# Two cross-attention layers on one core: loads in another order, bias rows, weight copies and a normalisation at other places

## The chip, the cores and the metric

One core of a Trainium2 chip runs the whole kernel. The metric is the device time of one launch in microseconds (us); smaller is better.

## The reference, cut to what matters

Two layers follow one another, on 8 batches of 256 queries (width 128) and a context of 512 rows (width 64) that both layers share.

```python
# layer 0 (softmax over the queries, then a layer norm)
q = x @ Wq0 + bq0;  k = c @ Wk0 + bk0;  v = c @ Wv0 + bv0
w = softmax(q @ k.T / sqrt(128), over the 256 queries)
x0 = w @ v + x
y  = (x0 - mean(x0)) * rsqrt(var(x0) + 1e-6) * gamma + beta
# layer 1 (softmax over the context)
Q = y @ Wq1 + bq1;  K = c @ Wk1 + bk1;  V = c @ Wv1 + bv1
out = y + softmax(Q @ K.T / sqrt(128), over the context) @ V @ Wo + bo
```

## The kernel before

The work goes batch by batch through a software pipeline written out by hand. Each engine has one loop over an index `i`; in one pass it runs steps of several batches, each step offset by a fixed number (`if_batch(step, i - 4)` runs the step for batch i - 4 if there is one). The order of the calls in the loop body is the order in which the engine executes, and every step begins with waits on counting semaphores that other engines raise. No planner is at work: the order on each engine is that of the text.

The steps of one batch b, in words. TensorE (PE): `mm_g0` (L382) makes folded queries g0; `mm_s0(b, h)` (L411, L412) two score halves of layer 0 with the context as weights, which needs `cT_ready >= b + 1`, so the low halves of the context of batch b; `mm_rT` (L511) and `mm_y` (L523) weighted sums; `mm_ynT` (L425) a transpose of the normalised rows; `mm_g1` (L432) folded queries of layer 1; `mm_s1(b, n)` (L445, L446) scores of layer 1; `mm_w1T` (L459), `mm_r1T` (L477), `mm_out` (L535) the rest of layer 1.

VectorE (DVE): `max0` (L759), `max1` (L792) row maxima; `low_g0` (L747), `low_g1` (L752) low halves of the folded queries; `repeat_g1` (L853) a copy of the high half; `copy_rT` (L849); `add_x` (L786); `variance` (L774, L777) the statistics of batch b; `norm(b, 0)` (L834) the normalisation of one half of the rows; `invert_z0` (L766); `scale_weights` (L731, L732), `scale_bias` (L736, L737) and `add_bias_rows` (L741, L742) once each; `round_cT_h1` (L843) and, for batch 0, `round_cT_hl` (L839).

ScalarE (ACT): `round_g0` (L611), `repeat_g0` (L663), `exp0` (L619, L621), `exp1` (L639), `round_g1` (L631), `copy_ynT` (L669), `norm(b, 1)` (L654) the other half of the rows, `round_cT_hl` (L659) for batches 1 to 5, and `copy_weights` (L597, L598) once.

GpSimd (POOL): `divide_ctx(b, h)` (L273), `invert_std(b)` (L283 to L289), `residual1(b)` (L298, L302), `low_cT(b)` (L264) the low half of the context, and once `shift_bc` (L334), the sum of two rows of the residual load. In its pass i it runs `divide_ctx(i, 0)`, `invert_std(i - 2)`, `divide_ctx(i, 1)`, `residual1(i - 4)`, `low_cT(i + 2)`, and behind these what stands under `if i == ...`. It also issues two casting DMAs (L311 in pass 2, L315 in pass 3) for the context of batches 6 and 7.

SyncE (SP) issues all other loads in a fixed order without a wait, and then the stores as the outputs come.

Three rules of the code bear on the steps below. `add_bias_rows` on VectorE adds `shift_bc` to a product in PSUM and so begins with a wait for GpSimd's `shift_bc_ready`; it runs in VectorE's pass 5. `repeat_g0(b)` on ScalarE waits for `low_g0(b)` on VectorE, and `mm_s0(b, ...)` waits for `repeat_g0(b)`. `mm_s1(0, n)` overwrites the PSUM banks in which the prepared products lie, and so waits until `copy_weights` and `add_bias_rows` have read them.

Of the kernel before, what the change touches and what calls it, by code (L numbers as in the profile page):

```python
# [56 lines left out]
EARLY = 6  # L57
FP = 1

LOADS = [(0, 1), (1, 2), (2, 3), (3, 4), (4, 6), (6, 8)]  # L60


def build(nc, xT, xr, ctxT, ctx, packA, packB, wv0, residual, out):
    es = ExitStack()
    with es:
# [150 lines left out]
        @block.sync  # L216
        def _(sp):
            sp.dma_start(pa[:, :], packA).then_inc(pa_in, 16)
            sp.dma_start(xT_sb[:, 0:T], xT[:, 0:T]).then_inc(x_in[0], 16)


            def load_scores(n):
                lo, hi = LOADS[n]
                sp.dma_start(xT_sb[:, lo * T:hi * T], xT[:, lo * T:hi * T]).then_inc(x_in[n], 16)
                sp.dma_start(ctxT_sb[0:L, lo * M:hi * M], ctxT[:, lo * M:hi * M]).then_inc(cT_in[n], 16)

            def load_values(n):
                lo, hi = LOADS[n]
                sp.dma_start(ctx_sb[:, lo:hi], ctx[:, lo:hi]).then_inc(c_in[n], 16)
                sp.dma_start(x_sb[:, lo:hi], xr[:, lo:hi]).then_inc(xr_in[n], 16)  # L230

            load_scores(1)
            load_values(0)
            load_scores(2)
            sp.dma_start(wv0_sb[:, :], wv0).then_inc(small_in, 16)
            load_values(1)
            sp.dma_start(pb[:, :], packB).then_inc(pb_in, 16)
            load_scores(3)
            sp.dma_start(res_sb[:, :, :], residual).then_inc(res_in, 16)
            load_values(2)  # L240
            load_scores(4)
            load_values(3)
            load_scores(5)
            load_values(4)
            load_values(5)
            for b in range(B - 1):
                sp.wait_ge(o_ready, b + 1)
                sp.dma_start(out[b].rearrange("(n p) e -> p n e", p=P), o_sb[:, b % 2]).then_inc(stored[b % 2], 16)
            sp.wait_ge(o_7_ready[1], 1)
            sp.dma_start(out[B - 1, P:T], o_sb[:, 1, 1]).then_inc(stored[1], 16)  # L250
            sp.wait_ge(stored[0], 16 * B // 2)
            sp.wait_ge(stored[1], 16 * B // 2)
            sp.wait_ge(stored_last, 16)

        @block.gpsimd
        def _(pool):
            def low_cT(b):

                if b < EARLY:
                    pool.wait_ge(cT_r1, b + 1)  # L260
                else:
                    pool.wait_ge(cT_h1_cast[load_of(b)], 16)
                pool.wait_ge(cT_in[load_of(b)], 16)
                pool.tensor_tensor(cT_hl[0:L, b], ctxT_sb[0:L, b * M:(b + 1) * M], cT_h1[0:L, b].bitcast(F32), ALU.subtract).then_inc(cT_ready, 1)  # L264

            def divide_ctx(b, h):

                pool.wait_ge(rz0_ready[h], b + 1)
                if b >= 2:
                    pool.wait_ge(rT_mm[h], b - 1)  # L270
                pool.wait_ge(c_in[load_of(b)], 16)
                tiles = slice(2 * h, 2 * h + 2)
                pool.tensor_tensor(ctxz[:, b % 2, tiles], ctx_sb[:, b, tiles],  # L273
                                   rz0[:, b % 2, tiles, None].to_broadcast([P, 2, LA]), ALU.mult).then_inc(ctxz_ready[h], 1)

            def invert_std(b):

                i = b % 2
                pool.wait_ge(mv_ready, NT * (b + 1))
                if b >= 2:  # L280
                    for n in range(NT):
                        pool.wait_ge(yn_ready[n], b - 1)
                pool.tensor_scalar(var_eps[:, i], mv[:, i, :, 1], EPS, 1.0, ALU.add, ALU.mult).then_inc(vareps_ready, 1)  # L283
                pool.tensor_scalar(nmean[:, i], mv[:, i, :, 0], -1.0, 0.0, ALU.mult, ALU.add).then_inc(nmean_ready, 1)
                pool.wait_ge(vareps_ready, b + 1)
                pool.tensor_tensor(rstd[:, i], var_eps[:, i], halves[:, :], ALU.pow).then_inc(rstd_ready, 1)
                pool.wait_ge(nmean_ready, b + 1)
                pool.wait_ge(rstd_ready, b + 1)
                pool.tensor_tensor(shift[:, i], nmean[:, i], rstd[:, i], ALU.mult).then_inc(shift_ready, 1)  # L289

            def residual1(b):

                i = b % 2
                if b == 0:
                    pool.wait_ge(prep_dve, ADDED)
                for n in range(NT):
                    pool.wait_ge(yn_ready[n], b + 1)
                pool.tensor_tensor(x1g[:, i], yn[:, i], gamma_bc[:, None, :].to_broadcast([P, NT, E]), ALU.mult).then_inc(x1g_ready, 1)  # L298
                pool.wait_ge(x1g_ready, b + 1)
                if b >= 2:  # L300
                    pool.wait_ge(o_ready, b - 1)
                pool.tensor_tensor(x1b[:, i], x1g[:, i], bias_bc[:, None, :].to_broadcast([P, NT, E]), ALU.add).then_inc(x1b_ready, 1)  # L302

            def if_batch(step, b, *half):
                if 0 <= b < B:
                    step(b, *half)


            def cast_cT_h1(n):
                lo, hi = LOADS[n]  # L310
                pool.dma_start(cT_h1[0:L, lo:hi], ctxT[:, lo * M:hi * M].rearrange("l (b m) -> l b m", m=M)).then_inc(cT_h1_cast[n], 16)  # L311

            def cast_cT_hl(n):
                lo, hi = LOADS[n]
                pool.dma_start(cT_hl[L:2 * L, lo:hi], ctxT[:, lo * M:hi * M].rearrange("l (b m) -> l b m", m=M)).then_inc(cT_hl_cast[n], 16)  # L315

            pool.memset(ident[:, :], 0.0).then_inc(ident_ready, 1)
            pool.wait_ge(ident_ready, 1)
            pool.affine_select(out=ident[:, :], in_=ident[:, :], compare_op=ALU.not_equal, fill=1.0, base=0,
                               pattern=[[-1, P]], channel_multiplier=1).then_inc(ident_ready, 1)  # L320
            pool.memset(halves[:, :], -0.5).then_inc(consts_ready, 1)
            pool.wait_ge(consts_ready, 1)
            pool.memset(cT_h1[L:R, 3:8].bitcast(F32), 1.0).then_inc(bias_rows_late, 1)
            pool.memset(cT_h1[L:R, 0:1].bitcast(F32), 1.0).then_inc(bias_rows_late, 1)
            pool.wait_ge(bias_rows_late, 2)
            for i in range(-4, B + 5):
                if_batch(divide_ctx, i, 0)
                if_batch(invert_std, i - 2)
                if_batch(divide_ctx, i, 1)
                if_batch(residual1, i - 4)  # L330
                if_batch(low_cT, i + 2)
                if i == 1:
                    pool.wait_ge(res_in, 16)
                    pool.tensor_tensor(shift_bc[:, :], res_sb[:, 1], res_sb[:, 2], ALU.add).then_inc(shift_bc_ready, 1)  # L334
                if i == 2:
                    cast_cT_h1(5)
                if i == 3:
                    cast_cT_hl(5)

        @block.tensor  # L340
        def _(pe):
# [92 lines left out]
            def mm_s1(b, n):  # L434
                pe.wait_ge(g1_ready, b + 1)
                if b == 0:
                    pe.wait_ge(prep_act, 3)
                    pe.wait_ge(prep_dve, ADDED)
                if b < FP:
# [147 lines left out]
        def _(act):  # L587
# [7 lines left out]
            def copy_weights():  # L595
                act.wait_ge(prep_mm, 4)
                a.activation(Wvo[0:L], pWvo, ACT.Copy).then_inc(prep_act, 1)  # L597
                a.activation(Wvo[L:2 * L], pWvo, ACT.Copy).then_inc(prep_act, 1)  # L598
# [88 lines left out]
            for i in range(-3, B + 4):  # L687
                if_batch(norm, i - 2, 1)
                if i == 2:
                    copy_weights()  # L690
                if_batch(round_g0, i + 3)
                if i == -2:
# [9 lines left out]
                if i + 3 > 1:  # L702
                    if_batch(repeat_g0, i + 3)
                if_batch(exp0, i + 2, 1)
                if 2 <= i + 4 < EARLY:
                    round_cT_hl(i + 4)
            copy_r1T_7(1)
            copy_r1T_7(0)
# [4 lines left out]
        def _(dve):  # L713
# [149 lines left out]

            for i in range(-1, B + 6):
                if_batch(repeat_g1, i - 6)
                if_batch(variance, i - 4)
                if i == 5:
                    scale_bias()
                if_batch(copy_rT, i - 3)
                if_batch(norm, i - 5, 0)  # L870
                if_batch(invert_z1, i - 7)
                if_batch(max0, i - 1, 0)
                if_batch(copy_w1T, i - 7)
# [1 line left out]
                if_batch(max1, i - 6, 1)  # L875
                if i < B + 5:
                    if_batch(write_out, i - 8)
                if i > 1:
                    if_batch(low_g0, i)
                if i == 4:  # L880
# [9 lines left out]
                if_batch(add_x, i - 3)  # L890
                if_batch(invert_z0, i - 1, 0)
                if_batch(low_g1, i - 5)
                if i == 5:
                    add_bias_rows()
                if i < 4:
                    if_early(round_cT_h1, i + 1)
                if i == 0:
# [53 lines left out]
```

## Time and profile before

| | us |
|---|---|
| median of 3 runs | 78.06 (77.3 to 81.17) |
| the profiled execution, its own time | 78.09 |
| its span, first to last instruction | 76.2 |
| PE busy | 70.7 (93%) |
| DVE busy | 60.8 (80%) |
| ACT busy | 55.7 (73%) |
| POOL busy | 43.7 (57%) |

The time of the execution is 1.9 us more than its span; that part lies ahead of the first and behind the last instruction. A busy share is a mean over the whole span. The engine that sets the time can be another one in each stretch, and the chain of waits, which is followed back from the last instruction, tells which.

### The profile page before, as it was taken

The numbers are of one execution on the slowest core, as the hardware profiler recorded it, in microseconds if no ns is written. First come the engines' busy times: TensorE is split into PE (matmuls) and PEld (weight loads), VectorE is DVE, ScalarE is ACT, GpSimd is POOL, SyncE is SP. The second block draws the span as 40 slices with busy tenths as digits, with TensorE's granted clock in tenths as the row PEclk, the third lists the DMA queues.
The fourth block names the chain that finished last, engine by engine and source line by source line (L and its number), as shares of the span: only waits on it lengthen the run. The fifth ranks groups of instructions, "written<-read, shape, count | busy, mean of one in ns | idle before, by whom it ended". The sixth has DMA issues, their size and how long they took to land.

```text
span 76.2 us, 1721 instructions
## 1 busy us (share of the span) xinstructions
PE 70.7 (93%) x434; PEld 51.7 (68%) x434; DVE 60.8 (80%) x180; ACT 55.7 (73%) x161; POOL 43.7 (57%) x84
## 2 busy tenths in 40 slices
PE   4999789999989969999999999999999989999970
PEld 3757474978758638688569947856976758486940
DVE  4456868599988899999968995976988988797640
ACT  3316899999999967999995987475278694939420
POOL 5938339386998949967964745652830890510200
DMA  0798889999934040000000020020002020100222
GB/s 11 241 256 243 223 245 311 181 266 182 322 101 131 0 138 4 0 0 0 0 0 9 0 69 0 0 69 4 0 14 63 0 73 0 46 23 0 77 69 69
DMA packets 5943, 6.55 MB, mean 86 GB/s; under 512 B 621, under 2 KB 4526, under 8 KB 5934
## 3 DMA queue, kind: packets, MB, share of 16 engines
q1 hardware_dynamic: 5550, 5.72, 28.5%
q0 software_dynamic: 160, 0.52, 2.3%
q10 hardware_dynamic: 224, 0.20, 0.8%
q8 instruction: 4, 0.07, 0.4%
q14 instruction: 5, 0.04, 0.2%
HBM read 5.39 MB, written 1.05 MB: 85 GB/s over the span
## 4 chain that ended last, share of the span: by engine, by line
PE 66%; ACT 16%; DVE 8%; issue 6%; DVEq 0%; ACTq 0%
PE WT L459 10%; PE WT L511 10%; PE bank L477 8%; PE S L445 5%; PE S L446 5%; PE S L347 4%; PE bank L432 4%; ACT w L621 4%; ACT w L619 4%; PE bank L535 4%; ACT g_hh L611 3%; PE bank L382 3%; PE WT L523 3%; ACT cT_hl L659 3%; DVE nmax L759 3%
## 5 line engine op out<-in xcount | busy, mean ns | idle before, releaser
L511 PE MATMUL WT<-w,ctxz 128*65 128x256 f32 x64 | 15.3, 381 | 0.0
L511 PEld LDWEIGHTS WT<-w,ctxz 128*65 128x65 f32 x64 | 8.4, 137 | 5.2 <-issue 1.2
L759 DVE TENSOR_REDUCE nmax<-S 128x2 f32<-128x512 f32 x16 | 10.9, 682 | 1.0 <-PE S L412 0.8
L273 POOL TENSOR_TENSOR ctxz<-ctx_sb,rz 128x130 f32<-128x130 f32 x16 | 7.2, 449 | 7.4 <-DVE rz L766 7.2
L639 ACT ACTIVATE w<-S,nmax 128x512 f32<-128x512 f32 x16 | 11.0, 687 | 0.2 <-DVE nmax L792 0.2
L792 DVE TENSOR_REDUCE nmax<-S 128x1 f32<-128x512 f32 x16 | 10.8, 677 | 0.2 <-PE S L446 0.2
L264 POOL TENSOR_TENSOR cT_hl<-ctxT_sb,cT_h 64x512 fp32r<-64x512 f32 x8 | 10.1, 1264 | 1.6 <-DVE cT_h L843 1.6
L646 ACT ACTIVATE w1T<-WT 128x512 f32<-128x512 f32 x8 | 4.8, 597 | 8.3 <-PE WT L459 8.3
L302 POOL TENSOR_TENSOR x1b<-x1g,bias_bc 128x256 f32<-128x256 f32 x8 | 5.8, 726 | 7.8 <-DVE o_sb L815 7.5
L459 PE MATMUL WT<-ident,w 128*128 128x128 f32 x64 | 9.7, 276 | 0.0
L411 PE MATMUL S<-g_hh,cT_hl 128*128 128x256 f32 x28 | 8.7, 332 | 1.0 <-ACT w L621 0.7
L459 PEld LDWEIGHTS WT<-ident,w 128*128 128x128 f32 x64 | 7.5, 140 | 3.1 <-issue 1.8
L619 ACT ACTIVATE w<-S,nmax 128x256 f32<-128x256 f32 x16 | 7.5, 471 | 0.5 <-DVE nmax L759 0.2
L445 PE MATMUL S<-cT_hl,g_hh 128*128 128x512 f32 x16 | 7.8, 489 | 0.0
L621 ACT ACTIVATE w<-S,nmax 128x256 f32<-128x256 f32 x16 | 7.5, 470 | 0.0
L412 PE MATMUL S<-g_lq,cT_h 97*128 97x256 f32 x28 | 7.3, 282 | 0.0
L411 PEld LDWEIGHTS S<-g_hh,cT_hl 128*128 128x128 f32 x28 | 5.3, 190 | 2.3 <-ACT w L621 1.9
L477 PE MATMUL bank<-w1T,ctx_sb 128*64 128x256 f32 x48 | 6.5, 391 | 0.3 <-issue 0.3
L446 PE MATMUL S<-cT_h,g_lq 97*128 97x512 f32 x16 | 6.4, 398 | 0.0
L283 POOL TENSOR_SCALAR var_eps<-mv 128x2 f32<-128x2 f32 x8 | 1.6, 197 | 7.9 <-DVE mv L777 7.8
L805 DVE COPY w1T<-WT 128x512 f32<-128x512 f32 x8 | 5.4, 677 | 0.8 <-PE WT L459 0.8
L298 POOL TENSOR_TENSOR x1g<-yn,res_sb 128x256 f32<-128x256 f32 x8 | 5.9, 735 | 0.0
(99 smaller groups left out, 165.0 us busy)
## 6 DMA issues: line engine op xcount, KB each, us to landing
out<-o_sb SPq DMA_DIRECT2D x7, 128.0 KB, 1.8
ctx_sb<-in_ctx SPq DMA_DIRECT2D x4, 130.0 KB, 4.0
ctx_sb<-in_ctx SPq DMA_DIRECT2D x2, 260.0 KB, 8.8
xT_sb<-in_xT SPq DMA_DIRECT2D x4, 128.0 KB, 3.6
x_sb<-in_xr SPq DMA_DIRECT2D x4, 128.0 KB, 4.0
xT_sb<-in_xT SPq DMA_DIRECT2D x2, 256.0 KB, 6.8
ctxT_sb<-in_ctxT SPq DMA_DIRECT2D x2, 256.0 KB, 7.8
x_sb<-in_xr SPq DMA_DIRECT2D x2, 256.0 KB, 8.9
```

The costliest lines, as they stand in the source:

```text
L264: pool.tensor_tensor(cT_hl[0:L, b], ctxT_sb[0:L, b * M:(b + 1) * M], cT_h1[0:L, b].bitcast(F32), ALU.subtract).then_inc(cT_ready, 1)
L411: t.matmul(S0[:, c], cT_hl[:, b, c * P:(c + 1) * P], g0_hh[:, b % 2], start=True, stop=False)
L445: t.matmul(S1[:, n], g1_hh[:, b % 2, n * P:(n + 1) * P], cT_hl[:, b], start=True, stop=False)
L446: t.matmul(S1[:, n], g1_lq[:, b % 2, n * P:(n + 1) * P], cT_h1[:, b], start=False, stop=True).then_inc(s1_mm[n], 1)
L459: last = t.transpose(WT[:, n, c], w1[:, b % 2, n, c * P:(c + 1) * P], ident[:, :])
L477: last = t.matmul((R1T_5 if b == 5 else R1T)[half], ctx_sb[:, b, c, 0:L], w1T[:, b % 2, c], start=(c < 2), stop=(c >= 2))
L511: last = t.matmul(RT, ctxz[:, b % 2, c], w0[:, b % 2, c], start=(c == 0), stop=(c == NM - 1))
L619: a.activation(w0[:, b % 2, 2 * h], S0[:, 2 * h], ACT.Exp, bias=nmax0[:, b % 2, 2 * h:2 * h + 1], accum_out=z0[:, b % 2, 2 * h:2 * h + 1])
L621: a.activation(w0[:, b % 2, 2 * h + 1], S0[:, 2 * h + 1], ACT.Exp, bias=nmax0[:, b % 2, 2 * h + 1:2 * h + 2], accum_out=z0[:, b % 2, 2 * h ...
L639: a.activation(w1[:, b % 2, n], S1[:, n], ACT.Exp, bias=nmax1[:, b % 2, n:n + 1], accum_out=z1[:, b % 2, n:n + 1]).then_inc(w1_ready[n], 1)
L759: v.tensor_reduce(nmax0[:, b % 2, 2 * h:2 * h + 2], S0[:, 2 * h:2 * h + 2], AX.X, ALU.max, negate=True).then_inc(nmax0_ready[h], 1)
L792: v.tensor_reduce(nmax1[:, b % 2, n:n + 1], S1[:, n], AX.X, ALU.max, negate=True).then_inc(nmax1_ready[n], 1)
```

## The change

Loads: batches 4 and 5 are loaded by two loads each way in place of one, and SyncE's order is by first use: the transposed inputs of the scores (`load_scores`) go ahead, context and x rows (`load_context`, `load_x`) behind, the residual rows behind the inputs of batch 5. GpSimd adds `shift_bc` in its pass 3 in place of pass 1. ScalarE copies the two weight copies one pass later and rounds the context of batch 5 behind `norm(0, 1)` in place of ahead of it. VectorE runs `norm(b, 0)` for b >= 1 ahead of `variance` and `copy_rT`, and `add_bias_rows` ahead of `low_g0(5)` in place of behind `low_g1(0)`. `mm_s1(0, 1)` no longer waits for the weight copies and the bias rows, `mm_s1(0, 0)` still does.

```diff
-LOADS = [(0, 1), (1, 2), (2, 3), (3, 4), (4, 6), (6, 8)]
+LOADS = [(0, 1), (1, 2), (2, 3), (3, 4), (4, 5), (5, 6), (6, 8)]
@@ SyncE
-            def load_values(n):
+            def load_context(n):
                 lo, hi = LOADS[n]
                 sp.dma_start(ctx_sb[:, lo:hi], ctx[:, lo:hi]).then_inc(c_in[n], 16)
+
+            def load_x(n):
+                lo, hi = LOADS[n]
                 sp.dma_start(x_sb[:, lo:hi], xr[:, lo:hi]).then_inc(xr_in[n], 16)
 
             load_scores(1)
-            load_values(0)
             load_scores(2)
+            load_context(0)
             sp.dma_start(wv0_sb[:, :], wv0).then_inc(small_in, 16)
-            load_values(1)
+            load_scores(3)
+            load_context(1)
+            load_x(0)
             sp.dma_start(pb[:, :], packB).then_inc(pb_in, 16)
-            load_scores(3)
+            load_scores(4)
+            load_context(2)
+            load_x(1)
+            load_scores(5)
             sp.dma_start(res_sb[:, :, :], residual).then_inc(res_in, 16)
-            load_values(2)
-            load_scores(4)
-            load_values(3)
-            load_scores(5)
-            load_values(4)
-            load_values(5)
+            load_context(3)
+            load_x(2)
+            load_context(4)
+            load_x(3)
+            load_scores(6)
+            load_x(4)
+            load_context(5)
+            load_x(5)
+            load_context(6)
+            load_x(6)
@@ GpSimd
                 if_batch(low_cT, i + 2)
-                if i == 1:
+                if i == 3:
                     pool.wait_ge(res_in, 16)
                     pool.tensor_tensor(shift_bc[:, :], res_sb[:, 1], res_sb[:, 2], ALU.add).then_inc(shift_bc_ready, 1)
                 if i == 2:
-                    cast_cT_h1(5)
+                    cast_cT_h1(6)
                 if i == 3:
-                    cast_cT_hl(5)
+                    cast_cT_hl(6)
@@ TensorE, mm_s1
                 if b == 0:
+                    pe.wait_ge(prep_dve, PREPARED)
+                if b == 0 and n == 0:
                     pe.wait_ge(prep_act, 3)
                     pe.wait_ge(prep_dve, ADDED)
@@ ScalarE
                 if i == 2:
+                    round_cT_hl(5)
+                if i == 3:
                     copy_weights()
...
-                if 2 <= i + 4 < EARLY:
+                if 2 <= i + 4 < EARLY - 1:
                     round_cT_hl(i + 4)
@@ VectorE
                 if_batch(repeat_g1, i - 6)
+                if i > 5:
+                    if_batch(norm, i - 5, 0)
                 if_batch(variance, i - 4)
                 if i == 5:
                     scale_bias()
                 if_batch(copy_rT, i - 3)
-                if_batch(norm, i - 5, 0)
+                if i == 5:
+                    norm(0, 0)
...
                     if_batch(write_out, i - 8)
+                if i == 5:
+                    add_bias_rows()
                 if i > 1:
                     if_batch(low_g0, i)
...
                 if_batch(low_g1, i - 5)
-                if i == 5:
-                    add_bias_rows()
```

## Rows read from the trace of the kernel before

**Rows 1.** The page: bytes moved by slice, the chain by engine.

```profile
GB/s 11 241 256 243 223 245 311 181 266 182 322 101 131 0 138 4 0 0 0 0 0 9 0 69 0 0 69 4 0 14 63 0 73 0 46 23 0 77 69 69
...
PE 66%; ACT 16%; DVE 8%; issue 6%; DVEq 0%; ACTq 0%
```

**Rows 2.** The chain in order of time: start us, us, what.

```profile
73.80 0.35 DVE o_sb L825
```

**Rows 3.** Windows of 5 us: length, then busy us of PE, PEld, DVE, ACT, POOL.

```profile
30.00:35.00 5.00, 5.00 (x32) 3.82 (x31) 4.93 (x16) 4.94 (x15) 4.13 (x8) 1.00 0.01 2
```

**Rows 4.** POOL in order of time: start, us, line, operation, idle before.

```profile
9.87 0.50 POOL L273 TENSOR_TENSOR ctxz<-ctx_sb,rz 128x130 f32<-128x130 f32 x1 [1.52 <-DVE rz L766]
...
16.39 0.44 POOL L334 TENSOR_TENSOR shift_bc<-res_sb 128x128 f32<-128x128 f32 x1
...
18.21 0.19 POOL L283 TENSOR_SCALAR var_eps<-mv 128x2 f32<-128x2 f32 x1 [0.44 <-DVE mv L777]
...
24.65 1.26 POOL L264 TENSOR_TENSOR cT_hl<-ctxT_sb,cT_h 64x512 fp32r<-64x512 f32 x1
25.86 0.62 POOL L315 DMA_DIRECT2D cT_hl<-in_ctxT  x1
...
27.91 0.19 POOL L283 TENSOR_SCALAR var_eps<-mv 128x2 f32<-128x2 f32 x1 [0.99 <-DVE mv L777]
...
31.35 1.27 POOL L264 TENSOR_TENSOR cT_hl<-ctxT_sb,cT_h 64x512 fp32r<-64x512 f32 x1
```

**Rows 5.** DVE in order of time, passes 5 and 6.

```profile
23.37 0.15 DVE L766 RECIPROCAL rz<-z 128x2 f32<-128x2 f32 x1
23.86 0.48 DVE L747 SCALAR_TENSOR_TENSOR g_lq<-bank,bg,g_hh 97x256 fp32r<-97x256 f32 x1 [0.35 <-ACT g_hh L611]
...
26.34 0.29 DVE L742 TENSOR_TENSOR bias_bc<-S,shift_bc 64x128 f32<-64x128 f32 x1
26.67 0.41 DVE L853 CAST g_hh<-g_hh 64x256 fp32r<-64x256 f32 x1
...
28.19 0.33 DVE L834 TENSOR_SCALAR yn<-y,mv,rstd 128x128 f32<-128x128 f32 x1
28.44 0.68 DVE L759 TENSOR_REDUCE nmax<-S 128x2 f32<-128x512 f32 x1
```

**Rows 6.** ACT in order of time, passes 2 to 4.

```profile
22.97 0.27 ACT L598 ACTIVATE Wvo<-S 64x128 f32<-64x128 f32 x1
...
25.49 0.41 ACT L663 ACTIVATE g_hh<-g_hh 64x256 fp32r<-64x256 f32 x1
...
29.34 0.47 ACT L619 ACTIVATE w<-S,nmax 128x256 f32<-128x256 f32 x1
...
32.28 0.41 ACT L663 ACTIVATE g_hh<-g_hh 64x256 fp32r<-64x256 f32 x1
```

**Rows 7.** PE in order of time: score products, the transpose of batch 1.

```profile
26.21 0.47 PE L411 MATMUL S<-g_hh,cT_hl 128*128 128x256 f32 x1
...
27.54 0.40 PE L446 MATMUL S<-cT_h,g_lq 97*128 97x512 f32 x1
28.58 0.44 PE L425 MATMUL bank<-ident,yn 128*128 128x128 f32 x2 [0.64 <-DVE yn L834]
...
32.91 0.36 PE L411 MATMUL S<-g_hh,cT_hl 128*128 128x256 f32 x1
```

**Rows 8.** The first context load: SP's issue; then KB each, us to landing.

```profile
2.69 0.58 SPq L229 DMA_DIRECT2D ctx_sb<-in_ctx  x1
...
ctx_sb<-in_ctx SPq DMA_DIRECT2D x1, 130.0 KB, 3.5
```

**Rows 9.** The chain again: the same two products early and late.

```profile
4.68 1.02 PE bank L382 x2
...
33.64 0.43 PE bank L382 x2
```

## The prediction

> **What bounds the kernel now.** I read the chain of waits by engine first: PE has 66% of it, ScalarE 16%, VectorE 8% [rows 1]. In order of time it shows where: ahead of 28.58 us most of its pieces are ScalarE's and VectorE's, and from the transpose of batch 1 at 28.58 to the last two sums at 73.80 it is PE's work with one short gap [rows 2, 7]. So 45.2 us at the end are a fixed amount of PE work, and a change moves the end by as much as it moves the moment from which PE runs without a gap. That is why an edit in the first 33 us counts in full, and one behind them only if PE begins to wait again.
>
> Next the windows: between 30 and 35 us PE is busy 5.00 of 5 us, but VectorE 4.93 and ScalarE 4.94 too [rows 3]. There the two have no spare time in which to catch up: if one of them is made late ahead of 30 us, it is still late when PE needs its result. The engines' own timelines then give the places at which the moved steps run. All diff places but the loads lie between 16 and 30 us.
>
> **The change part by part.**
>
> *The load order.* The bytes are the same, so the stream of loads ends when it did, in the 13th of the 40 slices of 1.9 us [rows 1]; SyncE has four more loads to issue, at up to 0.58 each [rows 8], and the stream is the slower of the two. The load that is pushed back where it is used soonest is the context of batch 0: it was issued at 2.69 and landed 3.5 later, at 6.2 [rows 8]; now 256 KB go ahead of it, about 1.0 us at the 240 to 260 GB/s of these slices [rows 1]. It lands at 7.2; its first use is at 9.87, and that use waited for VectorE's reciprocal [rows 4]. The cover is 2.7 us. If it were gone, GpSimd would be late by what is missing, not by more. The residual rows go back furthest, by some 640 KB or 2.6 us, but their use moves from 16.39 to 25.86 [rows 4]. The inputs of the scores come earlier, but none of their users behind batch 1 waited for a load, and the loads of batches 0 and 1 keep their place. Cost 0; bounds -0.3 and +0.3, a third of a microsecond being what one reshuffled load of 130 KB could move.
>
> *The sum shift_bc, and the bias rows that wait for it.* This is the step that decides. VectorE now runs the two additions of `add_bias_rows` ahead of `low_g0(5)`, that is behind the reciprocal at 23.37, so from about 23.5 [rows 5]. They wait for `shift_bc`, and that stands in GpSimd's pass 3, behind `low_cT(5)`, which runs from 24.65 for 1.26; the next instruction of GpSimd starts at 25.86 [rows 4]. GpSimd cannot be there sooner: its last idle time ahead of this is the one at 18.21, where it waits for VectorE's statistics of batch 0 [rows 4], which the change doesn't move; the 0.44 that `shift_bc` took at 16.39 [rows 4] is saved ahead of that idle time and so only makes it longer. So `shift_bc` is ready at 25.86 + 0.44 = 26.30 and VectorE stands still for 26.30 - 23.5 = 2.8 us.
>
> What is queued behind: the two additions (start to start 0.33 each by the second of them, 26.34 to 26.67 [rows 5]) end at 26.30 + 0.66 = 26.96, so `low_g0(5)` starts at 26.96 in place of 23.86: 3.1 late [rows 5]. The additions are then missing behind `low_g1(0)`, 0.65 back. From `repeat_g1(0)` (26.67 before) on, VectorE is 2.45 late [rows 5].
>
> Who waits for that. ScalarE's `repeat_g0(5)` ran at 25.49 and now at 26.96 + 0.48 = 27.45 [rows 5, 6]. `max0(5, 0)` goes from 28.44 to 30.9 and ends 0.68 later, so the exponentials of batch 5 start at 31.6 in place of 29.34: ScalarE is 2.25 late, and its `repeat_g0(6)`, at 32.28 before, ends at 32.28 + 2.25 + 0.41 = 34.95 [rows 5, 6]. GpSimd waits for the statistics of batch 2 (its 0.99 idle at 27.91); these are 2.45 late and lie behind `norm(1, 0)` besides, which takes 0.25 of VectorE's time (28.19 to 28.44): 2.7 late [rows 4, 5]. What follows on GpSimd without a gap ends with `low_cT(6)`, at 31.35 before, now at 34.05 to 35.3 [rows 4]. PE's first score product of batch 6 needs both, and started at 32.91 [rows 7]. The later of the two is GpSimd's: 35.3 and a tenth for the release, 35.4. PE is 2.5 late there; by ScalarE's path alone it would be 2.1 to 2.2.
>
> Is it given back? Behind this place PE has no gap to fill: the pieces of the chain lie end to end up to 73.80 [rows 2]. So 2.5 stays. Bounds for this term: +1.4 if only the transpose of batch 1 is late (next part), +2.8 if the whole stop of VectorE goes through.
>
> *Normalisation ahead of the statistics.* `norm(1, 0)` moves from 28.19 to right behind `repeat_g1(0)`, before at 26.67 + 0.41 = 27.1 [rows 5]. By itself that removes the wait of PE ahead of the transpose at 28.58, of 0.64 us; PE has the product before it done at 27.54 + 0.40 = 27.94 [rows 7]. With the stop, `norm(1, 0)` runs at 27.1 + 2.45 = 29.55 and the transpose at about 29.95, 1.4 late in place of 2.5. But that gain is lost at the score product of batch 6, which the statistics, now 0.25 later, release. For later batches PE is the bound and a normalisation that is ready sooner waits for PE: 0.
>
> *Weight copies and cast on ScalarE.* Two copies of 0.27 leave the stretch ahead of `round_g0(5)` [rows 6], and the cast of batch 5 changes places with `norm(0, 1)`. `round_g0(5)` comes about 0.5 sooner. Its user is `low_g0(5)`, which is now held by the bias rows: gain 0. The copies come back behind `norm(1, 1)`, where ScalarE has to wait for `max0(5, 0)` until 31.6 anyway: cost 0. Without the stop of VectorE the gain would be 0.5 on a chain that then ends in the transpose of batch 1, and the copies would cost up to 0.55 at 27.3.
>
> *The wait taken from mm_s1(0, 1).* That product waits for `repeat_g1(0)` as well, which VectorE runs behind the bias rows in either kernel. Nothing: 0.
>
> *TensorE's clock.* PE loses activity between 26.2 and 35 us: some 2.5 us more of idle time, in several pieces. The longest stands ahead of the score product of batch 5, which began at 26.21 and now waits for the end of `repeat_g0(5)` at 27.45 + 0.41 = 27.86: 1.65 [rows 6, 7]. The rows show two paces: the pair of products at 4.68 takes 1.02, the same pair at 33.64 takes 0.43 [rows 9], so 1.2 GHz early and 2.4 GHz later, and the gap of 0.64 ahead of 28.58 [rows 7] lies between warm products and left the pace as it was. The Trainium skill (TensorE: Matmul & The Clock Gate, Part 1) says that an array which has been idle goes back to half the rate until it has been busy again; by that rule products behind a gap could run at the early pace. No row of the kernel before shows such a fall; it is rival C below.
>
> Sum: 0 (loads) + 2.5 (bias rows behind a late sum) + 0 + 0 + 0 = +2.5 on the profiled execution of 78.09, whose span is 76.2 (1.9 around it): a span of 78.7 and a time of 80.6. The median of the runs shown, 78.06, is the same as that execution to 0.03.
>
> **The rivals.**
>
> *A: the stop is there, but is mostly absorbed.* PE is held only by the transpose of batch 1, 1.4 late, and the score product of batch 6 finds its operands. For it: ahead of 28.58 PE waited for others, so there is room there. Against it: VectorE and ScalarE are full in the window from 30 to 35 [rows 3], and GpSimd has 2.7 to make up with 0.3 of room between the end of `low_cT(6)` (32.62) and its use (32.91) [rows 4, 7]. Time 78.09 + 1.4 = 79.5.
>
> *B, the other side: VectorE doesn't stop.* It decides by one comparison: whether GpSimd ends `shift_bc` before VectorE comes to the bias rows at 23.5. Then the additions fill the 0.35 that VectorE idles ahead of `low_g0(5)` [rows 5], `norm(1, 0)` comes 1.1 sooner, PE's 0.64 in front of the transpose goes [rows 7], and the end with it: 78.09 - 0.6 = 77.5, at best 77.0 if the 0.5 of ScalarE counts as well. For it: it is what the new order of VectorE gives by itself. Against it: GpSimd would have to be 2.8 us sooner, and its row of work from 18.21 to 25.86 has no gap.
>
> *C: the stop, and the clock falls in it.* PE runs at the early pace for a while behind the gap at 26 us. Between 26.21 and 32.91 PE's products take some 6 us at full pace [rows 7]; if 2.5 to 3 us of them take 1.02 / 0.43 = 2.4 times as long [rows 9], that is up to 4 us more, of which about half lies in waits for VectorE (an estimate). Time about 80.6 + 2 = 82.6. For it: the longest gap, 1.65, is 2.6 times the 0.64 of before. Against it: it stands among products, and the pace was kept at the lesser gap. The page of the Trainium skill named above states the rule by which it would happen.
>
> **How the numbers follow.** The forecast (stop of VectorE, +2.1 to +2.8) has 0.75: 80.6, by itself 80.1 to 81.0. Rival A has 0.10 (79.5), B 0.08 (77.5), C 0.07 (82.6). Two per cent, about what a measurement of this kernel can tell from no change, are 1.56 us, so the borders are 76.5 and 79.65. Slower: the forecast, C, and 0.01 of A, with 0.03 off for unforeseen gains: 0.80. Same: A and most of B: 0.17. Faster: 0.03, for B with a gain in the first 20 us that I don't see. The range goes from 79.3, which takes in A, to 81.7, half the way to C, with the load term's 0.3 on either side in it.
>
> **What would show it.** In the profile after, VectorE has an idle time of some 2.8 us ahead of the two additions of the bias rows, put down to GpSimd's `shift_bc`, at about 23.5 to 26.3; `shift_bc` stands right behind the sixth `low_cT` and ahead of the second casting DMA; `low_g0(5)` starts near 27.0; the score product of batch 6 starts near 35.4 and the rest of PE's work takes as long as before. Wrong would be: VectorE without that idle time (B), the score product of batch 6 less than 2 us late (A), or products of 1.02 per pair behind 26 us (C). If GpSimd reaches `shift_bc` much sooner than 25.86, the argument falls as a whole.

## The result and the profile after

The changed kernel takes 80.38 us (median of 4, 80.19 to 80.72), the kernel before 77.76 beside it; the ratio is 1.0362 with a 95% interval of 1.028 to 1.0445. One of the four executions of the kernel before took 81.17, in a slow state, and the ratio leaves it out. The other three have a mean of 77.61, the changed kernel's four 80.42, so the change costs 2.8 us. The profiled execution took 80.19, with a span of 78.3.

The chain by engine comes first again, with the window from 30 to 35 us; they answer to [rows 1, 3]. In the window's row the columns are the length, then busy us of PE, PEld (PE's loading of weights), DVE, ACT and POOL, each with its number of instructions.

```profile
PE 43%; DVE 21%; issue 10%; ACT 9%; POOL 7%; DMA 4%; SPq 2%; DVEq 0%; POOLq 0%; ACTq 0%
...
30.00:35.00 5.00, 4.34 (x28) 3.26 (x27) 4.93 (x13) 4.66 (x16) 4.42 (x8) 1.00 0.01 2
```

PE's share of the chain fell from 66% to 43%, VectorE's rose from 8% to 21%, and GpSimd, which had no share to speak of, has 7%. In the window PE is no longer full, while VectorE still is. So for longer than before the end hangs on what VectorE and GpSimd deliver: in order of time the chain is VectorE's from the bias rows to a copy for PE at 35.32 and only from 35.87 on PE's, as it was from 28.58 on before [rows 2, 7]. The next view is VectorE in order of time (start, us, line, operation, idle time before and what ended it), which answers to [rows 5].

```profile
22.73 0.15 DVE L782 RECIPROCAL rz<-z 128x2 f32<-128x2 f32 x1
25.71 0.29 DVE L757 TENSOR_TENSOR bias_bc<-S,shift_bc 64x128 f32<-64x128 f32 x1 [2.84 <-POOL shift_bc L346]
...
26.36 0.48 DVE L763 SCALAR_TENSOR_TENSOR g_lq<-bank,bg,g_hh 97x256 fp32r<-97x256 f32 x1
...
28.26 0.29 DVE L869 CAST g_hh<-g_hh 64x256 fp32r<-64x256 f32 x1
28.58 0.35 DVE L850 TENSOR_SCALAR yn<-y,mv,rstd 128x128 f32<-128x128 f32 x1
...
29.78 0.68 DVE L775 TENSOR_REDUCE nmax<-S 128x2 f32<-128x512 f32 x1
...
33.52 0.89 DVE L869 CAST g_hh<-g_hh 64x256 fp32r<-64x256 f32 x1
34.44 0.35 DVE L850 TENSOR_SCALAR yn<-y,mv,rstd 128x128 f32<-128x128 f32 x1
...
35.32 0.40 DVE L865 COPY rT<-WT 65x256 f32<-65x256 f32 x1
...
64.31 0.74 DVE L869 CAST g_hh<-g_hh 64x256 fp32r<-64x256 f32 x1
```

The second row is the result: VectorE is idle for 2.84 us, and the trace names GpSimd's `shift_bc` as what ended it. The same stretch on GpSimd, answering to [rows 4]:

```profile
17.57 0.19 POOL L295 TENSOR_SCALAR var_eps<-mv 128x2 f32<-128x2 f32 x1 [0.44 <-DVE mv L793]
...
24.01 1.25 POOL L276 TENSOR_TENSOR cT_hl<-ctxT_sb,cT_h 64x512 fp32r<-64x512 f32 x1
25.23 0.44 POOL L346 TENSOR_TENSOR shift_bc<-res_sb 128x128 f32<-128x128 f32 x1
...
29.64 0.19 POOL L295 TENSOR_SCALAR var_eps<-mv 128x2 f32<-128x2 f32 x1 [1.31 <-DVE mv L793]
...
33.00 1.26 POOL L276 TENSOR_TENSOR cT_hl<-ctxT_sb,cT_h 64x512 fp32r<-64x512 f32 x1
...
64.17 0.73 POOL L310 TENSOR_TENSOR x1g<-yn,res_sb 128x256 f32<-128x256 f32 x1
```

And PE, answering to [rows 7]: the first score product of batch 1, that of batch 5, the transpose of batch 1, the first score product of batch 6, the transposed weights of batch 0, and at 65.11 a score product of layer 1.

```profile
9.00 0.38 PE L423 MATMUL S<-g_hh,cT_hl 128*128 128x256 f32 x1 [1.03 <-ACT w L635]
...
27.39 0.35 PE L423 MATMUL S<-g_hh,cT_hl 128*128 128x256 f32 x1 [1.61 <-issue]
...
29.18 0.38 PE L437 MATMUL bank<-ident,yn 128*128 128x128 f32 x2
...
34.47 0.36 PE L423 MATMUL S<-g_hh,cT_hl 128*128 128x256 f32 x1 [0.66 <-ACT g_hh L677]
...
35.87 0.63 PE L473 MATMUL WT<-ident,w 128*128 128x128 f32 x4 [0.25 <-DVE rT L865]
...
64.38 0.66 PE L473 MATMUL WT<-ident,w 128*128 128x128 f32 x4
65.11 0.50 PE L459 MATMUL S<-cT_hl,g_hh 128*128 128x512 f32 x1
```

Before these times are set against those of before, one thing has to be taken off. The first row, at 9.00, stood at 9.64 in the kernel before. That is 0.64 in the changed kernel's favour which it owes there to its execution, not to the change (last section), and the reciprocal at 22.73 is still 0.64 ahead of the one at 23.37 [rows 5]. These are the same places of the kernel before that have not been shown yet:

```profile
9.64 0.38 PE L411 MATMUL S<-g_hh,cT_hl 128*128 128x256 f32 x1 [0.54 <-ACT w L621]
...
33.97 0.63 PE L459 MATMUL WT<-ident,w 128*128 128x128 f32 x4
...
62.43 0.66 PE L459 MATMUL WT<-ident,w 128*128 128x128 f32 x4
62.98 0.50 PE L445 MATMUL S<-cT_hl,g_hh 128*128 128x512 f32 x1
```

And two rows of its VectorE, for the section on the prediction:

```profile
32.19 0.58 DVE L853 CAST g_hh<-g_hh 64x256 fp32r<-64x256 f32 x1
...
33.42 0.40 DVE L849 COPY rT<-WT 65x256 f32<-65x256 f32 x1
```

So, each shift with 0.64 added: the transpose of batch 1 is late by 29.18 - 28.58 + 0.64 = 1.24, the first score product of batch 6 by 34.47 - 32.91 + 0.64 = 2.20, the transposed weights of batch 0 by 35.87 - 33.97 + 0.64 = 2.54, the score product at 65.11 by 65.11 - 62.98 + 0.64 = 2.77. The span grew by 78.3 - 76.2 + 0.64 = 2.74, and the means behind the ratio differ by 80.42 - 77.61 = 2.81. Most of the loss is there at batch 6; half a microsecond comes behind it.

### The profile page after: what moved, and what is told of

Its sections match the earlier page's. It is cut to its first block, busy times and chain, and to the rows that moved or that the text cites. A ratio compares the mean times of both kernels' runs of the same rounds, so it can differ in the third digit from the quotient of the medians.

```text
span 78.3 us, 1724 instructions
## 1 busy us (share of the span) xinstructions
PE 70.2 (90%) x434; PEld 50.7 (65%) x434; DVE 61.1 (78%) x180; ACT 55.8 (71%) x161; POOL 43.4 (55%) x84
## 3 DMA queue, kind: packets, MB, share of 16 engines
HBM read 5.39 MB, written 1.05 MB: 82 GB/s over the span
## 4 chain that ended last, share of the span: by engine, by line
PE 43%; DVE 21%; issue 10%; ACT 9%; POOL 7%; DMA 4%; SPq 2%; DVEq 0%; POOLq 0%; ACTq 0%
PE WT L473 7%; PE WT L525 7%; PE bank L491 5%; DMA ctxT_sb<-in_ctxT 4%; PE S L459 4%; DVE nmax L775 4%; PE S L460 4%; PE bank L444 3%; PE bank L549 3%; DVE nmax L808 2%; PE WT L537 2%; DVE g_lq L768 2%; ACT w L633 2%; ACT w L635 2%; DVE cT_h L859 2%
## 5 line engine op out<-in xcount | busy, mean ns | idle before, releaser
L310 POOL TENSOR_TENSOR x1g<-yn,res_sb 128x256 f32<-128x256 f32 x8 | 5.8, 728 | 0.0
```

## The experiments

Each run is compared with the kernel before on the same chip; a ratio is to that kernel, with its 95% interval.

**The sum back in pass 1.** The changed kernel with one line moved back:

```diff
-                if i == 3:
+                if i == 1:
                     pool.wait_ge(res_in, 16)
```

> The changed kernel, with the sum shift_bc back in GpSimd's pass 1; all other edits stay. Theory (the late sum stops VectorE): the idle time of VectorE ahead of the bias rows, 2.84 us, goes, since the sum ends near 16 us, 6 us ahead of its use; the time falls from 80.4 to between 76.9 and 77.7. Rival (the loss comes from the other moved steps: the normalisation ahead of the statistics, the copies on ScalarE, the load order): within 0.5 of 80.4.

Measured: 77.86 us, ratio 1.0019 (0.9985 to 1.0052). Moving one addition of 0.44 us back removes the whole loss. VectorE's rows show the bias rows right behind the reciprocal, without an idle time:

```profile
23.25 0.15 DVE L782 RECIPROCAL rz<-z 128x2 f32<-128x2 f32 x1
23.44 0.29 DVE L757 TENSOR_TENSOR bias_bc<-S,shift_bc 64x128 f32<-64x128 f32 x1
```

The time is 0.2 above the expected interval, and no gain is left of the other edits, of which I had worked out 0.6. Where it went is in PE's rows of this run:

```profile
27.53 0.38 PE L437 MATMUL bank<-ident,yn 128*128 128x128 f32 x2
...
32.43 0.36 PE L423 MATMUL S<-g_hh,cT_hl 128*128 128x256 f32 x1 [0.49 <-issue]
...
33.83 0.63 PE L473 MATMUL WT<-ident,w 128*128 128x128 f32 x4 [0.24 <-DVE rT L865]
```

The transpose of batch 1 comes 1.05 sooner than at 28.58 [rows 7]; the score product of batch 6 is then idle for 0.49 and only 0.48 ahead; the weights of batch 0 wait 0.24 more for VectorE's copy and are 0.14 ahead. The gain is real at its place and gone 6 us later.

**The bias rows back behind low_g1(0).** The other end of the same wait:

```diff
-                if i == 5:
-                    add_bias_rows()
                 if i > 1:
                     if_batch(low_g0, i)
...
                 if_batch(low_g1, i - 5)
+                if i == 5:
+                    add_bias_rows()
```

> The changed kernel, with the bias rows back behind low_g1(0); the sum stays in GpSimd's pass 3. Theory: VectorE comes to the bias rows at about 25.3 in place of 22.9, the sum is ready at 25.7, so the idle time falls from 2.84 to 0.5 or less and the time to between 77.3 and 78.2. Rival (other moved steps): within 0.5 of 80.4.

Measured: 78.63, ratio 1.012 (1.0078 to 1.0163), 0.4 above the expected interval. The idle time is 0.54, close to the 0.5 at most that was expected:

```profile
25.73 0.29 DVE L757 TENSOR_TENSOR bias_bc<-S,shift_bc 64x128 f32<-64x128 f32 x1 [0.54 <-POOL shift_bc L346]
```

I had left out that the edit of the normalisation costs time by itself (0.6, below); that this is what lies above the interval fits, but no run separates it here.

**The pair alone, in the kernel before.** The same two moves, and none of the others:

```diff
-                if i == 1:
+                if i == 3:
                     pool.wait_ge(res_in, 16)
...
+                if i == 5:
+                    add_bias_rows()
                 if i > 1:
                     if_batch(low_g0, i)
...
                 if_batch(low_g1, i - 5)
-                if i == 5:
-                    add_bias_rows()
```

> The kernel before, with two edits of the change alone: the sum in GpSimd's pass 3 and the bias rows ahead of low_g0(5). Theory: these two carry the loss by themselves; idle time of VectorE of 2.6 to 2.9 us ahead of the bias rows, time 2.3 to 2.9 above the kernel before. Rival (a sum of small losses of other steps): less than 1.3 above it.

Measured: 80.24, ratio 1.0308 (1.0251 to 1.0364), so 2.4 by the ratio and 2.6 by the medians. The two moves carry most of the loss of 2.8, and all of it within the intervals. VectorE's rows have the same idle time, and something else:

```profile
12.71 0.42 DVE L843 CAST cT_h<-ctxT_sb 64x512 fp32r<-64x512 f32 x1 [0.42 <-DMA ctxT_sb<-in_ctxT]
...
17.16 0.42 DVE L843 CAST cT_h<-ctxT_sb 64x512 fp32r<-64x512 f32 x1 [0.61 <-DMA ctxT_sb<-in_ctxT]
...
26.43 0.29 DVE L741 TENSOR_TENSOR bias_bc<-S,shift_bc 64x128 f32<-64x128 f32 x1 [2.84 <-POOL shift_bc L334]
```

In this execution, whose first score product of batch 1 is at 9.00, the casts wait for the loads of batches 3 and 4 in their old order.

**The size of the wait.** Two kernels move the sum within GpSimd's pass 3, one ahead of `low_cT(5)`, one behind the issue of the casting DMA.

```diff
+                if i == 3:
+                    pool.wait_ge(res_in, 16)
+                    pool.tensor_tensor(shift_bc[:, :], res_sb[:, 1], res_sb[:, 2], ALU.add).then_inc(shift_bc_ready, 1)
                 if_batch(low_cT, i + 2)
```

> The changed kernel with the sum still in GpSimd's pass 3, but ahead of low_cT(5) in place of behind it, so 1.26 us sooner. A second size of the wait. Theory (the time follows the idle time of VectorE almost one for one): idle time 2.84 - 1.26 = 1.6, and between the 77.9 of no idle time and the 80.4 of 2.84 that gives 77.9 + 1.6 * 2.5 / 2.84 = 79.3, so 78.9 to 79.6. Rival (the wait counts only beyond some room): below 78.5.

```diff
                 if i == 3:
                     cast_cT_hl(6)
+                    pool.wait_ge(res_in, 16)
+                    pool.tensor_tensor(shift_bc[:, :], res_sb[:, 1], res_sb[:, 2], ALU.add).then_inc(shift_bc_ready, 1)
```

> The changed kernel, with the sum one place further back in GpSimd's pass 3: behind the issue of the casting DMA, which takes 0.62. A change of the size of the wait. Theory (the stop goes through one for one, since VectorE and ScalarE are full behind it): idle time 2.84 + 0.6 = 3.4, time 0.4 to 0.7 above 80.4. Rival A (most of the stop is absorbed): less than 0.2 above it.

The idle time ahead of the bias rows in the two runs, sooner and later:

```profile
24.52 0.29 DVE L757 TENSOR_TENSOR bias_bc<-S,shift_bc 64x128 f32<-64x128 f32 x1 [1.62 <-POOL shift_bc L345]
```

```profile
27.04 0.29 DVE L756 TENSOR_TENSOR bias_bc<-S,shift_bc 64x128 f32<-64x128 f32 x1 [3.49 <-POOL shift_bc L349]
```

Together with the two kernels above, the idle time of VectorE and the time of the kernel are:

| idle, us | time, us | ratio to before |
|---|---|---|
| 0 | 77.86 | 1.0019 |
| 1.62 | 79.01 | 1.0163 (1.0118 to 1.0208) |
| 2.84 | 80.38 | 1.0362 |
| 3.49 | 81.09 | 1.044 (1.0383 to 1.0497) |

Both new kernels came out as the theory had it (1.62 of idle time for 1.6, 3.49 for 3.4, the times at 79.01 and 0.7 above 80.4). From 1.62 on the time grows by 1.1 us for each microsecond of idle time (2.08 over 1.87), from 0 to 1.62 by 0.7. Most of it being absorbed (rival A) is out. That the first part of the stop meets some room and the rest goes through whole is suggested only: each time has an error of some 0.3 to 0.4 by its interval, and the two slopes differ by no more than that allows.

**The load order alone.** The kernel before with the change's order on SyncE and batches 4 and 5 apart (the first hunks of the diff).

> The kernel before with the load order of the change alone (and batches 4 and 5 apart). Theory of the prediction (every load lands ahead of its use): within 0.2 of the kernel before. Rival (in an execution in which PE comes to full pace early, VectorE's casts L843 wait for the context of batches 3 and 4, as they did for 0.42 and 0.61 us in the run that moved the sum and the bias rows alone; the new order takes that away): 0.2 to 0.5 below the kernel before, and no wait of L843 for a load behind batch 1.

Measured: 77.47, ratio 0.9982 (0.9955 to 1.0009), not to be told from none. In its profile the first score product of batch 1 is at 9.00 and no cast behind batch 1 waits for a load, as the rival said; the gain in the time, 0.1 to 0.2, is smaller than the 0.2 to 0.5 of the rival and within the error.

**The normalisation alone.** In the kernel before:

```diff
                 if_batch(repeat_g1, i - 6)
+                if i > 5:
+                    if_batch(norm, i - 5, 0)
                 if_batch(variance, i - 4)
...
                 if_batch(copy_rT, i - 3)
-                if_batch(norm, i - 5, 0)
+                if i == 5:
+                    norm(0, 0)
```

> The kernel before with the normalisation of one half ahead of the statistics, alone. Theory of the prediction (PE's 0.64 ahead of the transpose of batch 1 goes and stays gone): 0.5 to 0.7 below the kernel before. Rival (given back: the statistics come 0.25 later, GpSimd's low_cT(6) and with it PE's first score product of batch 6 wait for them, and PE waits for copy_rT(4) after that): within 0.25 of the kernel before, with PE idle ahead of L411 near 32.5 and ahead of L459 near 34.

Measured: 78.34, ratio 1.0079 (1.0049 to 1.0109). Neither: it is slower, by 0.6 us. A row of VectorE, then PE's rows:

```profile
23.18 0.15 DVE L766 RECIPROCAL rz<-z 128x2 f32<-128x2 f32 x1
...
27.53 0.38 PE L425 MATMUL bank<-ident,yn 128*128 128x128 f32 x2
...
32.83 0.36 PE L411 MATMUL S<-g_hh,cT_hl 128*128 128x256 f32 x1 [0.53 <-ACT g_hh L663]
...
34.23 0.63 PE L459 MATMUL WT<-ident,w 128*128 128x128 f32 x4 [0.24 <-DVE rT L849]
...
61.72 1.08 PE L477 MATMUL bank<-w1T,ctx_sb 128*64 128x256 f32 x8 [0.32 <-DVE o_sb L815]
```

The places are those the rival named. This execution is 0.19 ahead at the reciprocal (23.37 before), which is ahead of the moved step and has to be taken off. Then the transpose is 1.05 - 0.19 = 0.86 sooner, the score product of batch 6 is 0.11 late (32.83 for 32.91) with 0.53 of idle time ahead of it, and the weights of batch 0 are 0.26 + 0.19 = 0.45 late (33.97 before). It stays about so up to the last row, which stood at 61.41 before: 0.50 late. GpSimd's `low_cT(6)` starts at 31.36 for 31.35 [rows 4], so 0.2 late, about the 0.25 by which the rival had the statistics late, and it ends at 32.62, last of what the score product waits for; and VectorE's copy for the weights now stands behind the normalisation of batch 2.

**ScalarE's moves alone,** with the wait taken from `mm_s1(0, 1)`, in the kernel before:

```diff
                 if i == 2:
+                    round_cT_hl(5)
+                if i == 3:
                     copy_weights()
...
-                if 2 <= i + 4 < EARLY:
+                if 2 <= i + 4 < EARLY - 1:
```

> The kernel before with ScalarE's moves alone (weight copies one pass later, cast of batch 5 behind norm(0, 1)) and the wait taken from mm_s1(0, 1). Theory of the prediction (without the stop of VectorE the earlier round_g0(5) gives up to 0.5): VectorE's 0.35 idle ahead of low_g0(5) goes, 0.2 to 0.5 below the kernel before. Rival (the copies in pass 3 cost what they saved in pass 2): within 0.2 of it.

Measured: 77.47, ratio 0.9963 (0.9933 to 0.9994): a gain of 0.3 by the ratio, 0.1 by the medians. The interval, a gain of 0.05 to 0.5, holds all that the theory forecast (0.2 to 0.5) and also gains that the rival allows (below 0.2), so a small gain is shown and the two are not told apart.

The four parts alone give +3.08% (pair), +0.79% (normalisation), -0.18% (loads) and -0.37% (ScalarE), together +3.3% if they simply add; the whole change gives 3.6% with an interval from 2.8 to 4.45. Nothing more is needed to account for it.

**What gave the gain of the normalisation back.** Two kernels on top of the one with the sum in pass 1. The first lets GpSimd make the context of batch 6 ahead of the residual of batch 0:

```diff
+                if i == 4:
+                    low_cT(6)
                 if_batch(residual1, i - 4)
-                if_batch(low_cT, i + 2)
+                if i != 4:
+                    if_batch(low_cT, i + 2)
```

> The changed kernel with the sum in pass 1 and, on GpSimd, low_cT(6) ahead of residual1(0), which takes 1.5 us from the way to PE's first score product of batch 6. Theory (the gain at the transpose of batch 1 is given back at low_cT(6), 0.49, and at copy_rT(4), 0.24): the idle 0.49 ahead of L423 goes to 0.1 or less, but the wait for copy_rT(4), which hangs on VectorE, grows to 0.5 to 0.7; time within 0.3 of the 77.9 with the sum in pass 1 alone. Rival (low_cT(6) is the only cause): 0.4 to 0.6 below 77.9.

Measured: 77.65, ratio 1.0007 (0.9977 to 1.0037). PE's row for the weights of batch 0:

```profile
33.21 0.63 PE L476 MATMUL WT<-ident,w 128*128 128x128 f32 x4 [0.56 <-DVE rT L868]
```

The idle time at the score product of batch 6 is gone and that for VectorE's copy grew from 0.24 to 0.56. Freeing one place moved the wait to the next. The second kernel frees this one as well:

```diff
-                if i > 5:
-                    if_batch(norm, i - 5, 0)
+                if i == 6:
+                    norm(1, 0)
+                if i == 7:
+                    copy_rT(4)
                 if_batch(variance, i - 4)
...
-                if_batch(copy_rT, i - 3)
-                if i == 5:
-                    norm(0, 0)
+                if i != 7:
+                    if_batch(copy_rT, i - 3)
+                if i != 6:
+                    if_batch(norm, i - 5, 0)
```

> As the run with low_cT(6) first, and on VectorE the normalisation ahead of the statistics for batch 1 alone, and copy_rT(4) ahead of the statistics of batch 3. Theory: with both places freed the gain at the transpose of batch 1 is kept: neither wait above 0.2, time 0.4 to 0.9 below 77.9, so 77.0 to 77.5. Rival (another engine is just as late there): within 0.2 of 77.9.

Measured: 77.15, ratio 0.9905 (0.9873 to 0.9938). It is faster than the kernel before by 0.6 to 0.7 us and than the changed one by 3.2 (by the medians). Neither wait is there; PE waits 0.32 at the next place, ahead of the second row:

```profile
33.48 0.38 PE L440 MATMUL bank<-ident,yn 128*128 128x128 f32 x2
34.64 0.68 PE L540 MATMUL WT<-wv_sb,rT 65*128 65x128 f32 x4 [0.32 <-issue]
```

**The kernel before once more.**

> The kernel before, unchanged, to see what two profiles of one kernel differ by. Theory (the 0.64 us by which the changed kernel's profile is ahead at 9 us is TensorE's pace rising sooner in some executions of either kernel): the first score product of batch 1 starts at either about 9.0 or about 9.65, and where it is at 9.0 VectorE's casts wait for loads later on; times of single executions spread over 77.3 to 78.2. Rival (the 0.64 comes from the load order): 9.6 again.

Measured: 77.70, ratio 1.0003 (0.9974 to 1.0031). Its first score product of batch 1:

```profile
9.38 0.38 PE L411 MATMUL S<-g_hh,cT_hl 128*128 128x256 f32 x1 [1.08 <-ACT w L621]
```

Neither 9.00 nor 9.65: the two values of the theory were too few, and twelve of the thirteen profiles have values from 9.00 to 9.68. The times of its single executions spread from 77.41 to 77.87. That the 0.64 comes from the load order is out as well, since the pair alone, with the old order, had 9.00, and the changed kernel with the sum in pass 1, with the new order, had 9.68.

## Why the prediction was right, and which of its steps missed

*The sum and the bias rows.* Right in mechanism and close in each number up to the stop: 2.8 us of idle time forecast, 2.84 measured; `low_g0(5)` 3.1 late, measured 26.36 - 23.86 + 0.64 = 3.14; PE's gap ahead of the score product of batch 5 1.65, measured 1.61. GpSimd's row of work up to the sum was indeed the same, 0.63 sooner as a whole.

*How much of it passes on.* The term ("PE is 2.5 late there") was mis-sized by 0.3 at its first place: PE was to be 2.5 late at the score product of batch 6 and is 2.20. VectorE was to be 2.45 late from `repeat_g1(0)` on and is 28.26 - 26.67 + 0.64 = 2.23: before, it took 1.64 from `low_g0(5)` to `low_g1(0)` (23.86 to 25.50), with short waits in it, and now 1.40 (26.36 to 27.76), so the stop used up 0.24 of waits. GpSimd was the later of the two releasers, as forecast: `low_cT(6)` ends at 33.00 + 1.26 = 34.26 and the product starts at 34.47, while ScalarE's copy, which the row names, had ended at 33.33 + 0.41 = 33.74.

*"Behind this place PE has no gap to fill, so 2.5 stays."* This step failed, in the other direction: PE's work behind that place is not a fixed amount, it got 0.57 longer (2.77 - 2.20). 0.34 of that comes ahead of the weights of batch 0, which wait for VectorE's copy, and 0.23 up to the score product at 65.11, which waits for `repeat_g1` (64.31 + 0.74 = 65.05) and stands 0.73 behind the product ahead of it in place of 0.55 (62.43 to 62.98). The way to the 0.34 is in VectorE's rows. Its cast at 33.52 is 1.97 late (33.52 - 32.19 + 0.64), its copy at 35.32 is 2.54 late (33.42 before): the normalisation, now ahead of the copy, takes 0.26 of the 0.57 us that VectorE loses between the two (34.44 to 34.70, where the statistics start), and the cast itself, 0.89 long in place of 0.58, takes 0.31 (last section). The prediction had the warning in its own rows, VectorE busy 4.93 of 5 us [rows 3], and read the chain of PE's work behind 28.58 as if no other engine could be late there.

The two misses have opposite signs, so the sum of +2.5 stands beside +2.74 for the span with the early 0.64 added, and beside 2.8 by the ratio: the step came out 0.3 short. That the time itself, 80.6, is nearer to the 80.4 measured is luck: its base, the execution of 78.09, was 0.5 above the mean of 77.61 beside the changed kernel.

*The normalisation.* I had put it at 0 beside the stop and, by itself, at a gain of 0.64 that stays. By itself it costs 0.6. The transpose of batch 1 does come sooner, but "for later batches a normalisation that is ready sooner waits for PE: 0" left out what stands behind it on VectorE. Each pass puts the normalisation ahead of the statistics and of `copy_rT`, and with VectorE full between 30 and 35 us the copy that PE waits for is late by it. The two runs that freed the places one after the other bear this out: with GpSimd's place free the wait went to the copy, with the copy ahead of the statistics it went as well. The second of them also put the normalisation of the later batches back, so how much of its gain is owed to that is not shown.

*The loads.* 0 was right within the error. The reason was not general: "none of their users behind batch 1 waited for a load" holds in the execution that I read. In one that is ahead by 0.6 us at 9 us the casts wait 0.42 and 0.61 for the old order. The cover of a load is the lateness of its user, and that differs between executions of one kernel. What is left of the lead further on differs too: of the executions that are at 9.00, those with the new order are at 22.73 to 22.75 at VectorE's reciprocal (the changed kernel, the loads alone and two more), those with the old order at 23.18 (the normalisation) and 23.45 (the pair). So in an early execution the order seems to be worth 0.4 to 0.7 there; over all executions it is worth no more than the error.

*ScalarE's moves.* 0 beside the stop could not be tried apart from it; the up to 0.5 without the stop was on the right side, with 0.3 (0.05 to 0.5) measured by the ratio.

*TensorE's clock.* Rival C did not come: a pair of products behind the gap of 1.61 took 0.60 at 27.94 by the timeline (the chain counts less of a pair, 0.43 in [rows 9]), and 0.59 at 35.02 where PE is busy again. Both are the pace of 2.4 GHz, and no row shows a fall.

*The rivals.* B named the comparison that decides, and the run with the sum in pass 1 is its case: its time, forecast at 77.5 (at best 77.0), is 77.86; the normalisation's gain was given back. A is out by the 2.20 at the score product of batch 6 and by the table of idle times.

## What to carry to other kernels

When a step and the step that feeds it are moved on two engines, work out when the feeder runs on its own engine, in its own order: here a 0.44 us addition stood behind 7.7 us of work without a gap, and everything behind the waiting instruction paid. In a stretch where three engines are full, making one result sooner is worth only what the next result on each of the others allows; follow the gain to the next two or three places at which the bound engine waits, and move what feeds them too. And a load or a wait that shows no cost in one profile may do so in an execution that starts half a microsecond sooner.

## What the runs showed of the hardware that had not been expected

TensorE's pace rises at different moments in executions of one kernel, and this can move the whole first third of the trace. The first two pairs of L394 in the changed kernel, and of the same product (L382) in the kernel before:

```profile
4.31 0.67 PE L394 MATMUL bank<-xT_sb,W 128*97 128x256 f32 x2
...
5.08 0.67 PE L394 MATMUL bank<-xT_sb,W 128*97 128x256 f32 x2
```

```profile
4.53 1.17 PE L382 MATMUL bank<-xT_sb,W 128*97 128x256 f32 x2
...
5.71 1.06 PE L382 MATMUL bank<-xT_sb,W 128*97 128x256 f32 x2
```

Ahead of them PE had run the same ten warm-up products and the same small ones; in the first case it was at 2.4 GHz by 4.3 us, in the second it was still at 1.2 GHz at 6 us. The granted clock is printed as 1.00 in both windows, so it is the durations that tell. That it is the execution and not the kernel shows in the second profile of the kernel before:

```profile
4.71 0.60 PE L382 MATMUL bank<-xT_sb,W 128*97 128x256 f32 x2
```

Here PE is at 2.4 GHz by 4.7 us, but comes to the pair 0.40 later than at 4.31, and the first score product of batch 1 is 0.38 later (9.38 for 9.00). So the pace is one cause of a late start and not the only one. Whoever compares two profiles should first compare such a pair, its start and its length, and take the difference off.

VectorE's small cast L869 takes 0.29 us at 59.89, with GpSimd idle from 58.90 to 61.26, but 0.89 at 33.52 and 0.74 at 64.31. The long ones end 0.15 after an instruction of GpSimd that was running when they began: 34.41 after `low_cT(6)` at 34.26, and 65.05 after L310 at 64.17 + 0.73 = 64.90. The Trainium skill (SBUF — State Buffer, SBUF: two separate sides) says that VectorE and GpSimd share one pair of ports, that of a GpSimd instruction and a VectorE instruction which needs this pair the one that starts first holds it for its whole length, and that the other is blocked. The long casts agree, and by that rule the 0.60 and 0.45 above 0.29 are the time that they were blocked; three more casts begin in the last 0.02 to 0.07 us of a GpSimd instruction and take 0.29, which is too close to its end to tell. The cast was long in the kernel before too, 0.58 at the most. In the changed kernel it met the same GpSimd work at an earlier point, and the 0.31 more is part of the 0.57 that PE lost behind batch 6.
